# A fused two-layer network on one core: output biases as one-row products, mixture tables loaded with the attention, kept rows added in the mixture's last phase, decayed queries ahead of gathers

## Chip, cores and metric

The kernel runs on one core of a Trainium2 chip, in one launch. The metric is device microseconds; the time before is the median of three runs. Engines are PE (TensorE; PEld are its weight loads), DVE (VectorE), ACT (ScalarE), POOL (GpSimd) and SP (SyncE, which issues most DMAs).

## What is computed

The reference builds h, 8 sequences of 333 rows of 256 values, and passes it through four blocks, each added to h:

```python
h = concat(ssm_kernel(x), embedding(x_txt))              # 256 + 77 rows each
h = h + linear_attention(layernorm(h))                    # softmax over q and k, ln, @ Wo.T + bo
h = h + mixture(layernorm(h))                             # 4 rounds: top 2 of 4 experts, cur = cur + out
h = h + retention(layernorm(h))                           # decayed scores, ln, gate, @ Wo + bo
h = h + experts(layernorm(h))                             # 1 of 16 experts, and a shared one
```

The mixture works on `cur`, the normalised rows: after four rounds `cur` itself is what is added to h. So h as it was before the layernorm, the "kept rows", has to be kept somewhere and added at the end.

## The kernel before

Rows are tiled by 111: h is one tile `[111, 24, 256]` in SBUF, three tiles for each of the eight sequences. Each stage is a block of its own; engines meet at a barrier at its end, and inside it each engine runs its own list in program order, with semaphores between the lists.

**`normalise` (L469)** turns h into `x_t` for the attention (n0) and the retention (n2), while SP loads the stage's inputs (`load_all`, L463), all on one semaphore. For n2 POOL gathers the first late rows beside it (`late.gather(0)`).

**`linear_attention` (L558).** DVE places scaled queries (`place_q`, L829), PE turns keys and queries, makes states and outputs for the eight sequences. After the second normalisation (`normal_row`, L877) each tile is turned (L711), scaled on ACT (L784), multiplied with `w_o` (L719, two fp32 products, four records in the trace) and added to h by DVE (`add_row`, L881), then its statistics are taken (L885). POOL adds the bias `b_o` to all of h at once (L635), after `k_max_ok`; DVE waits for it (`bias_added`) before the first `normal_row`. SP first zeroes four arrays in DRAM (L613, 15 MB), waits for the last output, then issues four loads of 2 MB of the mixture's weights (L618) and then six stores of four tiles of h each to `h_dram` (L621), each when its rows are ready. These are the kept rows.

**`recursive_mixture` (L921).** Its SP list starts with nine loads of tables and biases (L1033). The rows are in two groups of 12 tiles. An exchange makes gate products (L1125, L1134; the first waits for `gate_loaded`), chooses experts and places on DVE, and scatters the rows by expert (POOL, L1089). Eight phases follow, one group's round each, in 24 windows of 128 rows: SP loads a window of x (L1040), PE turns it (L1149) and multiplies it (L1162, L1171, L1180), SP stores y (L1044). In windows 4 to 9 of a phase the other group's rows are gathered back and added (`add_rows`). In the last phase, SP loads the kept rows of group 0 into the room of the gathered rows, at windows 11 (8 tiles) and 17 (4 tiles), and DVE adds them two tiles at a time and takes statistics (`finish_rows`, L1466):

```python
KEPT_LOADS = {TURN_AT + GB: (0, KEPT_ROOM), TURN_AT + GB + 6: (KEPT_ROOM, GT)}
```

SP issues such a load ahead of the window's x load, on the same queue.

**`retention` (L1570).** Group 1's last outputs are still to be gathered. `LateRows` (L1542) gathers them in four parts of six indirect DMAs (L1565) and holds the kept rows of group 1 (`late.kept`, one load of 1.3 MB, L1632). POOL's list:

```python
late.gather(1)
for n in range(2):
    add_kept(n)          # L1645, waits for kept_loaded
...
decay_rows(0)            # L1656, the queries times their decay
for n in range(2, LATE_B):
    late.gather(n)
    add_kept(n)
```

and then for each batch `decay_rows`, bias additions to h (`add_bias`, L1640) and the gate product (L1664). DVE joins the late rows (`join`, L2042 to L2050) after batches 0 to 2, after `kept_added`. PE's order over the eight batches is written out by hand; `outputs(b, 1)` (L1773) needs `q_d_ok`, and `last_product(b - 2, part)` (L1810) runs in batch b, DVE's `add` (L2030) behind it. The bank MISC is shared by the turned keys, states (L1759), means (L1789), variances (L1797) and the last product. All inputs are on one semaphore of ten loads, which every engine awaits first.

The shared and routed experts follow (`route_and_share`, `routed_experts`) and are not touched.

Of the kernel before, what the change touches and what calls it, by code (L numbers as in the profile page):

```python
# [6 lines left out]
F32 = mybir.dt.float32  # L7
# [11 lines left out]
CHUNK = S // 3  # L19
# [443 lines left out]
def load_all(sp, loads, loaded):  # L463
    for dst, src in loads:
# [4 lines left out]
def normalise(nc, name, src, dst_t, ident, ident_ready, loads, loaded, stats, n=NT, beside=None):  # L469

    with ExitStack() as ctx:
# [15 lines left out]
        @block.sync  # L487
        def _(sp):
            load_all(sp, loads, loaded)
# [50 lines left out]
class LinearInputs:  # L540

    def __init__(self, nc, io, ctx):
        def sb(name, shape):
# [9 lines left out]
        self.loads = [(self.w_qv, io["la_w_qv"]), (self.w_k, io["la_w_k"]), (self.b_qv, io["la_b_qv"]), (self.cols, io["la_cols"]),  # L553
                      (self.w_o, io["la_w_o"]), (self.b_o, io["la_b_o"]), (self.head_mask, io["head_mask"])]
        self.loaded = ctx.enter_context(nc.semaphore("la_loaded"))


def linear_attention(nc, io, h, h_stats, x_t, to_zero, h_dram, h_stored, room, w_room, w_loaded, inputs, ident, ident_ready):  # L558


    with ExitStack() as ctx:
# [31 lines left out]
        n_t_ok, o_mult, h_ok, bias_added = sem("n_t_ok"), sem("o_mult"), sem("h_ok"), sem("bias_added")  # L593
        k_inv_ok, zero_ok, zeroed = sem("k_inv_ok"), sem("zero_ok"), sem("zeroed")
        k_red, stats_ok, out_stats = sem("k_red"), sem("stats_ok"), sem("out_stats")
        zeros = sb("zeros", [128, D + 1])
        ps = ctx.enter_context(nc.psum_tensor("la_ps", [128, 8, 512], F32))
# [12 lines left out]
        def _(sp):  # L610
            sp.wait_ge(zero_ok, 1)
# [28 lines left out]
        def _(pe):  # L640
# [148 lines left out]
        def _(v):  # L789
# [84 lines left out]
            v.wait_ge(bias_added, 1)  # L874
# [46 lines left out]
def recursive_mixture(nc, io, h, h_stats, x_sorted, y_sorted, h_dram, h_stored, w_lo, w_loaded, place, weight, ident):  # L921

    with ExitStack() as ctx:
# [23 lines left out]
        w_g = sb("w_g", [128, KC, ROUNDS, EXPERTS])  # L947
        b_g = sb("b_g", [CHUNK, ROUNDS, EXPERTS])
        before = sb("before", [CHUNK, 2, EXPERTS, EXPERTS])
        early = sb("early", [CHUNK, CHUNK])  # L950
        ones = sb("ones", [CHUNK, CHUNK])
        numbers = sb("numbers", [CHUNK, NW])
        fills = sb("fills", [CHUNK, MOST])
        keep = sb("keep", [CHUNK, EXPERTS * GT])
# [18 lines left out]
        loaded, gate_loaded, bias_loaded = sem("loaded"), sem("gate_loaded"), sem("bias_loaded")  # L973
        ones_ok, dve, var_ready, root_done = sem("ones_ok"), sem("dve"), sem("var_ready"), sem("root_done")
        kept_loaded, w_hi_ok, w_lo_ok = sem("kept_loaded"), sem("w_hi_ok"), sem("w_lo_ok")
# [17 lines left out]
        KEPT_ROOM = 2 * RING  # L993
        kept = y_rows[:].rearrange("p r k d -> p (r k) d")
        KEPT_LOADS = {TURN_AT + GB: (0, KEPT_ROOM), TURN_AT + GB + 6: (KEPT_ROOM, GT)}
        KEPT_ADDS = {TURN_AT + GB + 2 + n + (2 if GU * n >= KEPT_ROOM else 0): GU * n for n in range(GB)}
        assert max(KEPT_ADDS) < NW
# [29 lines left out]
        def _(sp):  # L1027
            for dst, name in ((w_g, "mo_w_g"), (b_g, "mo_b_g"), (before, "before"), (early, "early"), (numbers, "mo_numbers"),
                              (keep, "mo_keep"), (fills, "mo_fills"), (b1, "mo_b1"), (b2, "mo_b2")):
                src = io[name]  # L1030
                if src.shape[0] == 1:
                    src = src.broadcast_to([dst.shape[0]] + list(src.shape[1:]))
                sp.dma_start(dst[:], src).then_inc(gate_loaded if dst is w_g else bias_loaded if dst in (b1, b2) else loaded, 16)  # L1033
# [81 lines left out]
        def _(pe):  # L1115
# [100 lines left out]
            pe.wait_ge(gate_loaded, 16)  # L1216
# [4 lines left out]
            pe.wait_ge(loaded, 16 * 6)  # L1221
# [1643 lines left out]
```

## Time and profile before

| what | value |
|---|---|
| runs | 2517.95, 2520.12, 2521.48 us; median 2520.12 |
| profiled execution | 2521.53 us, span 2519.7 |
| mean granted clock of TensorE | 0.92 |
| busy | PE 84%, PEld 72%, DVE 56%, ACT 35%, POOL 31% |
| DMA | 171.85 MB, 68 GB/s over the span |
| attention, with embedding's end | 150 to 365 us |
| mixture, up to its first window | 365 to 474 us |
| mixture, windows | 474 to 1867 us |
| retention, with its normalisation | 1867 to 2168 us |

Busy time by stage says where PE's work sets the pace and where a chain of waits does; the timeline by engine then shows each hole, with the idle time before an instruction and what released it in brackets. PEclk is the granted clock of TensorE: 1.00 is 2.4 GHz, 0.50 is 1.2 GHz. The DMA share is that of 16 engines.

### The profile page before, as it was taken

To read this page: it belongs to the slowest core of one execution; us is meant where nothing else is said; L and a number is where in the kernel's file an instruction comes from. 1 tells how busy PE (TensorE), PEld (TensorE's weight loads), DVE (VectorE), ACT (ScalarE), POOL (GpSimd) and SP (SyncE) were. 2 spreads that over 40 slices of the span, in tenths; PEclk is the share of its full clock that TensorE was granted. 3 is DMA by queue.
4 is the path that set the end of the run, shared out by engine and by line. 5 is a ranking of instruction groups with operands and counts; after the bars stand their busy time and mean duration, and the time that the engine had idled before them with its cause. 6 is when DMAs were issued, how large, how long until landed. Compare 5 with 4: busy or idle time off the path is not lost. (4 is left out here: it accounts for less than half of the span.)

```text
span 2519.7 us, 48022 instructions
## 1 busy us (share of the span) xinstructions
PE 2120.2 (84%) x14556; PEld 1801.8 (72%) x14557; DVE 1412.0 (56%) x2753; ACT 872.1 (35%) x1752; POOL 770.1 (31%) x599
## 2 busy tenths in 40 slices
PE   3068762499999999999999999999876788699898
PEld 1054652498989988989988989898764565589854
DVE  8976873255565554555655655656445766443322
ACT  1033442233333333333333333333232343253232
POOL 6001204305314523442353145233026111217232
PEclk9578885799999999999999999999888998699999
DMA  2007141213213322222232133223133000005232
GB/s 76 0 2 209 66 172 63 52 35 83 68 51 86 81 57 66 76 74 63 68 83 62 52 83 83 56 74 81 46 89 76 1 1 1 5 5 186 99 116 79
DMA packets 167675, 171.85 MB, mean 68 GB/s; under 512 B 74881, under 2 KB 151529, under 8 KB 165820
## 3 DMA queue, kind: packets, MB, share of 16 engines
q1 hardware_dynamic: 88794, 115.17, 14.5%
q0 software_dynamic: 78656, 53.66, 9.3%
q8 instruction: 143, 2.34, 0.4%
q14 instruction: 82, 0.67, 0.1%
HBM read 93.64 MB, written 75.65 MB: 67 GB/s over the span
## 5 line engine op out<-in xcount | busy, mean ns | idle before, releaser
L1180 PE MATMUL mo_ps<-mo_w_hi,mo_g_hi 128*128 x1536 | 467.1, 304 | 7.6 <-DVE mo_y L1457 7.5
L1449 DVE TENSOR_TENSOR mo_g_lo<-mo_ps,mo_g_hi 128x512 fp32r<-128x512 f32 x384 | 265.5, 691 | 369.0 <-ACT mo_g_hi L1260 368.9
L1089 POOL DMA_INDIRECT mx_sorted<-h,mo_place x192 | 276.6, 1441 | 571.9 <-issue 455.4
L1180 PE MATMUL mo_ps<-mo_w_lo,mo_g_hi 128*128 x1536 | 435.2, 283 | 0.0
L1180 PE MATMUL mo_ps<-mo_w_hi,mo_g_lo 128*128 x1536 | 434.7, 283 | 0.0
L1255 ACT ACTIVATE mo_g<-mo_g 128x512 f32<-128x512 f32 x384 | 242.7, 632 | 536.1 <-DVE mo_g L1444 533.6
L1444 DVE TENSOR_TENSOR mo_g<-mo_ps,mo_b 128x512 f32<-128x512 f32 x384 | 264.8, 690 | 221.9 <-PE mo_ps L1162 212.9
L1101 POOL DMA_INDIRECT mo_y_rows<-my_sorted,mo_place x168 | 230.7, 1373 | 369.0 <-issue 285.7
L1162 PE MATMUL mo_ps<-mo_w_hi,mo_x_hi 128*128 x768 | 306.3, 399 | 7.7 <-issue 6.6
L1162 PE MATMUL mo_ps<-mo_w_hi,mo_x_lo 128*128 x768 | 305.1, 397 | 0.0
L1162 PE MATMUL mo_ps<-mo_w_lo,mo_x_hi 128*128 x768 | 302.0, 393 | 0.0
L1180 PEld LDWEIGHTS mo_ps<-mo_w_hi,mo_g_hi 128*128 128x128 f32 x1536 | 293.8, 191 | 11.1 <-issue 10.5
L1180 PEld LDWEIGHTS mo_ps<-mo_w_hi,mo_g_lo 128*128 128x128 f32 x1536 | 294.5, 192 | 0.0
L1180 PEld LDWEIGHTS mo_ps<-mo_w_lo,mo_g_hi 128*128 128x128 f32 x1536 | 293.0, 191 | 0.0
L1171 PE MATMUL mo_ps<-ident,mo_g 128*128 128x128 f32 x1536 | 232.3, 274 | 0.8
L1260 ACT CAST mo_g_hi<-mo_ps 128x512 fp32r<-128x512 f32 x384 | 218.3, 568 | 0.4 <-PE mo_ps L1171 0.4
L1171 PEld LDWEIGHTS mo_ps<-ident,mo_g 128*128 128x128 f32 x1536 | 185.7, 141 | 29.3 <-issue 3.6
L1251 ACT CAST mo_x_hi<-mo_ps 128x256 fp32r<-128x256 f32 x192 | 71.6, 373 | 386.0 <-PE mo_ps L1149 386.0
L1162 PEld LDWEIGHTS mo_ps<-mo_w_lo,mo_x_hi 128*128 128x128 f32 x768 | 145.5, 189 | 33.5
L1162 PEld LDWEIGHTS mo_ps<-mo_w_hi,mo_x_hi 128*128 128x128 f32 x768 | 147.0, 191 | 27.0 <-issue 8.4
L1162 PEld LDWEIGHTS mo_ps<-mo_w_hi,mo_x_lo 128*128 128x128 f32 x768 | 147.0, 191 | 15.8
L1149 PE MATMUL mo_ps<-ident,mo_x 128*128 128x128 f32 x384 | 74.5, 276 | 78.9 <-DMA mo_x<-mx_sorted 78.9
(397 smaller groups left out, 3331.1 us busy)
## 6 DMA issues: line engine op xcount, KB each, us to landing
mo_x<-mx_sorted SPq DMA_DIRECT2D x192, 128.0 KB
my_sorted<-mo_y SPq DMA_DIRECT2D x192, 128.0 KB
mo_w_lo<-in_mo_w_dram SPq DMA_DIRECT2D x4, 2048.0 KB, 14.1
mx_sorted<-la_zeros SPq DMA_DIRECT2D x2, 3072.0 KB, 13.8
x_sorted<-la_zeros SPq DMA_DIRECT2D x1, 4626.0 KB, 34.7
ex_x<-x_sorted SPq DMA_DIRECT2D x36, 128.5 KB, 2.1
h_sorted<-la_zeros SPq DMA_DIRECT2D x1, 4608.0 KB, 38.0
ex_h_rows<-h_sorted SPq DMA_DIRECT2D x36, 128.0 KB, 2.0
```

The lines of the kernel that those rows point to most:

```text
L1089: gp.indirect_dma_start(x_sorted[grp], bass.IndirectOffsetOnAxis(ap=place[:, grp, k, t:t + 1].bitcast(U32), axis=0), row_of(grp, t), None) ...
L1101: gp.indirect_dma_start(y_rows[:, t % RING, k, :], None, y_sorted[grp], bass.IndirectOffsetOnAxis(ap=place[:, grp, k, t:t + 1].bitcast(U32 ...
L1149: mm = pe.transpose(ps[:, XT, 256 * s + WIN * k:256 * s + WIN * k + WIN], x[:, s, 128 * k:128 * k + 128], ident[:])
L1162: mm = pe.matmul(ps[:, HID + hf, :], xs[:, s, a, :], w1[part][:, ds(e, 1), a, at:at + HALF].rearrange("p o f -> p (o f)"), start=(a == 0 a ...
L1171: mm = pe.transpose(ps[:, TURN + hf, 128 * f:128 * f + 128], g[:, hf, 128 * f:128 * f + 128], ident[:])
L1180: mm = pe.matmul(ps[:, Y, 256 * s:256 * s + D], gs[:, hf, 128 * f:128 * f + 128], w2[part][:, ds(e, 1), HF * hf + f, :].rearrange("p o d - ...
L1251: nc.scalar.copy(x_hi[:, s].rearrange("p k t -> p (k t)"), ps[:, XT, 256 * s:256 * s + 256]).then_inc(x_hi_ok, 1)
L1255: nc.scalar.activation(g[:, hf, :], g[:, hf, :], ACT.Gelu_apprx_tanh).then_inc(gelu_ok, 1)
L1260: nc.scalar.copy(g_hi[:, hf, :], ps[:, TURN + hf, :]).then_inc(hi_ok, 1)
L1444: v.tensor_tensor(g[:, hf, :], ps[:, HID + hf, :], b1[:, ds(e, 1), HALF * hf:HALF * hf + HALF].rearrange("p o f -> p (o f)"), ALU.add).the ...
L1449: v.tensor_tensor(g_lo[:, hf, :], ps[:, TURN + hf, :], g_hi[:, hf, :].bitcast(F32), ALU.subtract).then_inc(lo_ok, 1)
```

## The change

1. Output biases are no longer added to h on POOL. In the attention and the retention the last product of a tile gets a third accumulating product, of a row of ones (111 columns) with the one-row bias. The waits for `bias_added` go.
2. The mixture's seven tables move into tiles that live across the attention; SP loads them at the attention's start, ahead of the zero fills. b1 and b2 are still loaded at the mixture's start.
3. In the attention SP issues one weight load before the stores of h and one after each of the first three stores, instead of all four ahead.
4. In the last phase all 24 tiles of kept rows are loaded, in twelve loads of two tiles at windows 11 to 22 with a ring of four, and added in windows 12 to 23; statistics are still taken for group 0 alone.
5. The retention has no kept rows left: `late.kept`, its load and `add_kept` go. POOL's `decay_rows(0)` stands ahead of gathers 1 to 3.
6. The retention's inputs are on two semaphores, four loads for the projections and six for the rest.

```diff
@@ linear_attention, SP
+            load_all(sp, next_loads)
             sp.wait_ge(zero_ok, 1)
...
-            for n in range(WPARTS):
+            def load_weights(n):
                 at = slice((W1N + W2N) // WPARTS * n, (W1N + W2N) // WPARTS * (n + 1))
                 sp.dma_start(w_room[:, at].bitcast(F32), io["mo_w"][:, at]).then_inc(w_loaded[n], 16)
+
+            load_weights(0)
             for n in range(NT // 4):
                 sp.wait_ge(h_ok, 4 * n + 4)
                 sp.dma_start(h_dram[:, 4 * n:4 * n + 4, :], h[:, 4 * n:4 * n + 4, :]).then_inc(h_stored[4 * n // GT], 16)
+                if n < WPARTS - 1:
+                    load_weights(n + 1)
@@ linear_attention, POOL
+            g.memset(ones[:], 1.0).then_inc(ones_ok, 1)
...
-            g.wait_ge(loaded, 16 * 7)
-            g.wait_ge(k_max_ok, 1)
-            g.tensor_tensor(h[:], h[:], b_o[:].unsqueeze(1).broadcast_to([CHUNK, NT, D]), ALU.add).then_inc(bias_added, 1)
@@ linear_attention, PE, project_row
-                    mm = pe.matmul(ps[0:CHUNK, RING + t % RING, 0:D], x_s[:, t % RING, k, :], w_o[:, k, :],
-                                   start=(k == 0), stop=(k == KC - 1))
-                mm.then_inc(o_mult, 1)
+                    pe.matmul(ps[0:CHUNK, RING + t % RING, 0:D], x_s[:, t % RING, k, :], w_o[:, k, :], start=(k == 0), stop=False)
+                pe.matmul(ps[0:CHUNK, RING + t % RING, 0:D], ones[0:1, :], b_o[0:1, :], start=False, stop=True).then_inc(o_mult, 1)
@@ linear_attention, DVE
-            v.wait_ge(bias_added, 1)
@@ recursive_mixture, SP
-            for dst, name in ((w_g, "mo_w_g"), (b_g, "mo_b_g"), (before, "before"), (early, "early"), (numbers, "mo_numbers"),
-                              (keep, "mo_keep"), (fills, "mo_fills"), (b1, "mo_b1"), (b2, "mo_b2")):
+            for dst, name in ((b1, "mo_b1"), (b2, "mo_b2")):
...
-                    if is_last(ph) and w in KEPT_LOADS:
-                        first, end = KEPT_LOADS[w]
+                    if is_last(ph) and 0 <= w - KEPT_AT < KEPT_N:
+                        n = w - KEPT_AT
                         sp.wait_ge(row_ok, (PHASES + 1) * GT)
-                        wait_if(sp, kept_added, first and first // GU)
-                        sp.dma_start(kept[:, 0:end - first, :], h_dram[:, first:end, :]).then_inc(kept_loaded, 16)
+                        wait_if(sp, kept_added, n - RING + 1)
+                        sp.dma_start(kept[:, n % RING * GU:n % RING * GU + GU, :], h_dram[:, n * GU:n * GU + GU, :]).then_inc(kept_loaded[n % RING], 16)
@@ recursive_mixture, DVE
-                def finish_rows(t):
...
+                def finish_rows(n):
+                    v.wait_ge(kept_loaded[n % RING], 16 * (n // RING + 1))
+                    v.wait_ge(row_ok, (PHASES + 1) * GT)
+                    if n == GB:
+                        v.wait_ge(scattered, PHASES * 16 * 2 * GT)
+                    part = h[:, n * GU:n * GU + GU, :]
+                    v.tensor_tensor(part, part, kept[:, n % RING * GU:n % RING * GU + GU, :], ALU.add).then_inc(kept_added, 1)
+                    if n < GB:
...
@@ retention, SP and POOL
-            sp.dma_start(late.kept, late.kept_dram).then_inc(kept_loaded, 16)
             sp.dma_start(next_raw, io["sh_w"]).then_inc(next_staged, 16)
...
             g.memset(v_pad[:], 0.0).then_inc(pad_ok, 1)
-            late.gather(1)
-            for n in range(2):
-                add_kept(n)
+            g.wait_ge(rest_loaded, REST_LOADED)
...
             decay_rows(0)
-            for n in range(2, LATE_B):
+            for n in range(1, LATE_B):
                 late.gather(n)
-                add_kept(n)
-            g.wait_ge(loaded, LOADED)
...
-                if b < 2:
-                    add_bias(2 * b)
-                    add_bias(2 * b + 1)
...
-                if 2 <= b < 2 + B - LATE_B:
-                    add_bias(b + 2)
@@ retention, PE, last_product
+                    mm = pe.matmul(ps[0:CHUNK, MISC, D * (j % 2):D * (j % 2) + D], ones[0:1, :], b_o[0:1, :], start=False, stop=True)
                 mm.then_inc(wo_mult, 1)
@@ retention, DVE
-                v.wait_ge(bias_added, b + 1)
...
-                v.wait_ge(kept_added, n + 1)
```

## Rows read from the trace of the kernel before

**Rows 1.** Windows by stage: us, busy of PE, PEld, DVE, ACT, POOL; PEclk, DMA share, GB/s
```profile
365.00:474.00 109.00, 16.72 (x80) 15.30 (x81) 31.21 (x74) 20.05 (x24) 49.74 (x24) 0.50 0.22 67
474.00:1867.00 1393.00, 1363.12 (x9361) 1236.38 (x9360) 779.01 (x1624) 518.86 (x1052) 457.56 (x336) 0.99 0.25 66
```
**Rows 2.** Timeline, attention: start us, us, instruction, [idle before, releaser]
```profile
279.05 13.95 DVE L829 TENSOR_TENSOR la_q_rows<-room,la_q_inv 111x384 f32<-111x384 f32 x2
279.29 13.30 POOL L635 TENSOR_TENSOR h<-h,la_b_o 111x6144 f32<-111x6144 f32 x1 [24.09 <-DVE la_k_max L823]
...
293.06 0.82 PE L677 MATMUL la_ps<-ident,la_q_rows 111*128 111x111 f32 x3 [11.08 <-DVE la_q_rows L829]
```
**Rows 3.** Timeline, end of the attention, DVE's last step and SP's last store
```profile
358.95 0.74 DVE L885 BATCH_NORM_STATS2 h_stats<-h 111x6 f32<-111x256 f32 x2
...
359.06 4.58 SPq L621 DMA_DIRECT2D h_rows<-h  x1
```
**Rows 4.** Timeline, start of the mixture, PE
```profile
383.38 1.00 PE L1125 MATMUL mo_ps<-ident,h 111*128 111x111 f32 x4 [13.78 <-DMA mo_w_g<-in_mo_w_g_dram]
```
**Rows 5.** Timeline, last phase: turns of x on PE, and one x load behind kept rows
```profile
1756.64 0.38 PE L1149 MATMUL mo_ps<-ident,mo_x 128*128 128x128 f32 x2
1757.34 0.38 SPq L1040 DMA_DIRECT2D mo_x<-mx_sorted  x1
1771.21 0.69 PE L1149 MATMUL mo_ps<-ident,mo_x 128*128 128x128 f32 x2 [7.66 <-DMA mo_x<-mx_sorted]
1779.85 0.38 PE L1149 MATMUL mo_ps<-ident,mo_x 128*128 128x128 f32 x2
...
1806.80 0.38 PE L1149 MATMUL mo_ps<-ident,mo_x 128*128 128x128 f32 x2
1817.23 0.69 PE L1149 MATMUL mo_ps<-ident,mo_x 128*128 128x128 f32 x2 [3.55 <-DMA mo_x<-mx_sorted]
1826.68 0.38 PE L1149 MATMUL mo_ps<-ident,mo_x 128*128 128x128 f32 x2
```
**Rows 6.** Timeline, retention, first batch: POOL's kept rows and PE's decayed queries
```profile
1915.27 3.56 POOL L1645 TENSOR_TENSOR h<-h,ex_w_gu 111x768 f32<-111x768 f32 x2 [19.25 <-DMA ex_w_gu<-h_rows]
...
1920.12 1.17 PE L1773 MATMUL re_ps<-re_q_d,re_state 128*128 128x111 f32 x4 [10.47 <-POOL re_q_d L1656]
```
**Rows 7.** Timeline, retention, second batch: a moment step, and PE's wait
```profile
1943.63 4.78 DVE L437 TENSOR_TENSOR ex_w_gu<-h_stats 111x6 f32<-111x6 f32 x1
...
1956.82 2.56 PE L1797 MATMUL re_ps<-re_sq,re_share 128*128 128x333 f32 x4 [8.57 <-DVE re_state L2002]
```
**Rows 8.** Timeline, attention, rows of h: two additions in a row; twelve last products
```profile
349.48 0.42 DVE L881 TENSOR_TENSOR h<-h,la_ps 111x256 f32<-111x256 f32 x1
...
350.53 0.42 DVE L881 TENSOR_TENSOR h<-h,la_ps 111x256 f32<-111x256 f32 x1
...
355.82 2.75 PE L719 MATMUL la_ps<-la_w_o,la_x_s 128*111 128x256 f32 x12
```
**Rows 9.** Timeline, retention: products with 32 rows of weights
```profile
2041.36 1.02 PE L1745 MATMUL re_ps<-re_q_h,re_k_t 32*111 32x222 f32 x16
```
**Rows 10.** Kept load alone; then an x load's issue and the end of its traffic
```profile
1761.00:1761.50 0.50, 0.50 (x6) 0.50 (x5) 0.13 (x1) 0.34 (x1) 0.00 (x0) 1.00 0.19 82
...
1780.16 0.43 SPq L1040 DMA_DIRECT2D mo_x<-mx_sorted  x1
...
1782.00:1782.50 0.50, 0.50 (x4) 0.41 (x4) 0.48 (x1) 0.00 (x0) 0.00 (x0) 1.00 0.00 0
```
**Rows 11.** Timeline, retention: two joins' first halves on DVE
```profile
1928.69 3.80 DVE L2042 SCALAR_TENSOR_TENSOR ex_w_gu<-ex_w_gu,mo_weight,h 111x256 f32<-111x256 f32 x3
...
1934.59 1.25 DVE L2042 SCALAR_TENSOR_TENSOR ex_w_gu<-ex_w_gu,mo_weight,h 111x256 f32<-111x256 f32 x3
```
**Rows 12.** Timeline, retention: DVE's wait for a last product; eight of its records late
```profile
2067.28 0.69 DVE L2030 TENSOR_TENSOR h<-h,re_ps 111x512 f32<-111x512 f32 x1 [3.12 <-PE re_ps L1810]
...
2159.55 3.75 PE L1810 MATMUL re_ps<-re_w_o,re_zg 128*111 128x256 f32 x8 [8.24 <-POOL re_zg L1664]
```

More of the change, by code:

```diff
@@ L460, in inverse_root, with load_all, normalise @@
     c.wait()
-def load_all(sp, loads, loaded):
-    for dst, src in loads:
+def load_all(sp, loads):
+    for dst, src, loaded in loads:
         shape = list(dst.shape)
         sp.dma_start(dst[:], src if list(src.shape) == shape else src.broadcast_to(shape)).then_inc(loaded, 16)
-def normalise(nc, name, src, dst_t, ident, ident_ready, loads, loaded, stats, n=NT, beside=None):
+def normalise(nc, name, src, dst_t, ident, ident_ready, loads, stats, n=NT, beside=None):
     with ExitStack() as ctx:
@@ L488, in _ @@
         def _(sp):
-            load_all(sp, loads, loaded)
+            load_all(sp, loads)
         if beside is not None:
@@ L552, in __init__, with sb, linear_attention @@
         self.head_mask = sb("head_mask", [128, 128])
-        self.loads = [(self.w_qv, io["la_w_qv"]), (self.w_k, io["la_w_k"]), (self.b_qv, io["la_b_qv"]), (self.cols, io["la_cols"]),
-                      (self.w_o, io["la_w_o"]), (self.b_o, io["la_b_o"]), (self.head_mask, io["head_mask"])]
         self.loaded = ctx.enter_context(nc.semaphore("la_loaded"))
-def linear_attention(nc, io, h, h_stats, x_t, to_zero, h_dram, h_stored, room, w_room, w_loaded, inputs, ident, ident_ready):
+        self.loads = [(dst, io[name], self.loaded) for dst, name in (
+            (self.w_qv, "la_w_qv"), (self.w_k, "la_w_k"), (self.b_qv, "la_b_qv"), (self.cols, "la_cols"), (self.w_o, "la_w_o"),
+            (self.b_o, "la_b_o"), (self.head_mask, "head_mask"))]
+class MixtureTables:
+    def __init__(self, nc, io, ctx):
+        def sb(name, shape):
+            return ctx.enter_context(nc.sbuf_tensor("mo_" + name, shape, F32))
+        self.w_g = sb("w_g", [128, KC, ROUNDS, EXPERTS])
+        self.b_g = sb("b_g", [CHUNK, ROUNDS, EXPERTS])
+        self.before = sb("before", [CHUNK, 2, EXPERTS, EXPERTS])
+        self.early = sb("early", [CHUNK, CHUNK])
+        self.numbers = sb("numbers", [CHUNK, NW])
+        self.fills = sb("fills", [CHUNK, MOST])
+        self.keep = sb("keep", [CHUNK, EXPERTS * GT])
+        self.loaded = ctx.enter_context(nc.semaphore("mo_tables_loaded"))
+        self.loads = [(dst, io[name], self.loaded) for dst, name in (
+            (self.w_g, "mo_w_g"), (self.b_g, "mo_b_g"), (self.before, "before"), (self.early, "early"), (self.numbers, "mo_numbers"),
+            (self.keep, "mo_keep"), (self.fills, "mo_fills"))]
+def linear_attention(nc, io, h, h_stats, x_t, to_zero, h_dram, h_stored, room, w_room, w_loaded, inputs, next_loads, ident, ident_ready):
     with ExitStack() as ctx:
@@ L596, in linear_attention @@
         zeros = sb("zeros", [128, D + 1])
+        ones = sb("ones", [1, CHUNK])
         ps = ctx.enter_context(nc.psum_tensor("la_ps", [128, 8, 512], F32))
@@ L946, in recursive_mixture @@
         x_f = sb("x_f", [128, GU, KC, CHUNK])
[L947 to L950, printed above, removed]
+        w_g, b_g, before, early, numbers, fills, keep = (given.w_g, given.b_g, given.before, given.early, given.numbers, given.fills,
+                                                         given.keep)
         ones = sb("ones", [CHUNK, CHUNK])
-        numbers = sb("numbers", [CHUNK, NW])
-        fills = sb("fills", [CHUNK, MOST])
-        keep = sb("keep", [CHUNK, EXPERTS * GT])
         lg = sb("lg", [CHUNK, GT, EXPERTS])
@@ L1215, in _ @@
             turn_rows(0, 0, 0)
-            pe.wait_ge(gate_loaded, 16)
+            pe.wait_ge(loaded, 16 * 7)
             for b in range(GB):
@@ L1220, in _ @@
                 logits(0, b, 0)
-            pe.wait_ge(loaded, 16 * 6)
             count(0)
@@ L1327, in choose @@
                 c = Chain(v, gate_dve, ex * STEPS)
-                v.wait_ge(loaded, 16 * 6)
+                v.wait_ge(loaded, 16 * 7)
                 by_pair = [CHUNK, GT, EXPERTS, EXPERTS]
@@ L1464, in phase @@
                 parts = iter(())
-                def finish_rows(t):
-                    n, room = t // GU, t % KEPT_ROOM
-                    v.wait_ge(kept_loaded, 16 * (1 + t // KEPT_ROOM))
-                    part = h[:, t:t + GU, :]
-                    v.tensor_tensor(part, part, kept[:, room:room + GU, :], ALU.add).then_inc(kept_added, 1)
-                    v.wait_ge(kept_added, n + 1)
-                    for k in range(t, t + GU):
-                        v.bn_stats(h_stats[:, k, :], h[:, k, :]).then_inc(stats_ok, 1)
+                def finish_rows(n):
[6 more added lines that the diff above has]
+                    if n < GB:
+                        v.wait_ge(kept_added, n + 1)
+                        for t in range(n * GU, n * GU + GU):
+                            v.bn_stats(h_stats[:, t, :], h[:, t, :]).then_inc(stats_ok, 1)
                 for w in range(NW):
@@ L1580, in retention @@
         decay_q, decay_k, causal, head_mask = inputs.decay_q, inputs.decay_k, inputs.causal, inputs.head_mask
-        loaded = inputs.loaded
+        loaded, rest_loaded = inputs.loaded, inputs.rest_loaded
+        ones = sb("ones", [1, CHUNK])
         b_q = sb("b_q", [128, KC, 2])
@@ L1967, in _ @@
             v.memset(share[:], 1 / D)
+            v.memset(ones[:], 1.0)
             v.wait_ge(loaded, LOADED)
@@ L2791, in build @@
             room = w_gu[:].rearrange("p e k f -> p (e k f)")
-            late = LateRows(nc, stage, room, mix_place, mix_weight, my_sorted[1], h_dram)
-            normalise(nc, "n2", h, x_t, ident, ident_ready, inputs.loads, inputs.loaded, h_stats[:, 0:GT, :], GT,
+            late = LateRows(nc, stage, room, mix_place, mix_weight, my_sorted[1])
+            normalise(nc, "n2", h, x_t, ident, ident_ready, inputs.loads, h_stats[:, 0:GT, :], GT,
                       lambda g: late.gather(0))
```

74 lines of the change are left out of this document (34 added, 40 removed).

## The prediction

> **What bounds the kernel now.** I read the busy time by stage first. In the mixture's steady stretch, 474 to 1867 us, PE is busy 98% of the time [rows 1]; an edit on another engine pays there only where it opens or closes a gap on PE. The stage ahead of it, 365 to 474 us, is the opposite: PE is busy 17 of 109 us at the half clock [rows 1], and the time is a chain of single steps. So I looked for the holes of PE and asked for each what ended it. There are five that the diff touches.
>
> First, at 281 us in the attention, DVE's first two products for q_rows take 13.95 us. POOL's addition of the output bias to all of h starts 0.24 us later and runs 13.30 us, and PE then has sat idle for 11.08 us [rows 2]. Second, DVE ends the attention at 359.69 us, but SP is still issuing the last store of h until 363.64 us [rows 3]. Third, the gate's products wait 13.78 us for `mo_w_g`, which is issued only when the mixture begins, behind those stores [rows 4]. Fourth, in the last phase PE waits 7.66 and 3.55 us for a window of x that lies behind the two big loads of kept rows [rows 5]. Fifth, in the retention PE waits 10.47 us for decayed queries that stand on POOL behind two additions of kept rows, which themselves waited 19.25 us for their load [rows 6], and 8.57 us for a DVE that POOL's additions hold up [rows 7].
>
> **The sum**, against the profiled execution's own 2521.5 us (1.8 above its span, 1.4 above the median of the three runs).
>
> **1. Bias addition off POOL in the attention.** PE's 11.1 us wait goes [rows 2]. Late next is PE's own work: DVE's following step needs the keys' transposes, which are done before the wait begins. The clock had fallen in a 2.5 us gap before this, so I count nothing more for it: -11.1. Bounds -9.5 and -13.
>
> **2. One-row products in the attention.** 24 tiles get one fp32 product of 256 columns, two records each. No row shows one with a single row of weights. Twelve records of 256 columns with 128 rows take 2.75 us, 0.23 each less the drain, so 0.217 [rows 8]; sixteen of 222 columns with 32 rows take 1.02 us, 0.064 each, but four of those run side by side [rows 9]. The new product has 256 columns and follows products that fill the array, so I take the first: 48 x 0.217 = +10.4; the lower bound is 48 x 0.064 = +3.1. It is on the path: rows of h leave one per 1.06 us, which is what six PE records of this loop add up to (4 x 0.217 + 2 x 0.095) [rows 8], and DVE, busy 1.06 too, is then no longer the limit. The Trainium skill (TensorE: Matmul & The Clock Gate, section Part 2: What happens when you issue a matmul) says weight loading and streaming go by columns and that the number of rows doesn't matter; by it the sum would be the upper value. The rows can't show it.
>
> **3. The store queue.** The stores follow the rows, now 1.5 us apart, and three quarters of the weights go between them on SP. A transfer of 111 rows keeps a share of 0.19, three of 16 engines, at 82 GB/s [rows 10], so a store of 444 KB takes 5.5 to 5.7 us and six of them 34; a weight part adds 4.9 us to those three. SP was held 4.58 us at the last store because about three stores were still queued. The same rule puts SP's end at about 360.6 where DVE's comes at 359.0 (359.7 - 11.1 + 10.4). The attention thus ends 3.0 us sooner. Bounds: 0 (SP held as long as before) and -5. The weights land some 15 us later than before but ahead of their first use, in the split after the places; the first half's stores, on which the rows of group 0 wait, land about 8 us ahead. The seven table loads go on SP ahead of the zero fills, 0.4 us of issue each: 3 us on a queue whose next user comes 60 us after those fills have landed, so nothing. What is queued behind is the fills alone.
>
> **4. Tables loaded early.** -13.8 [rows 4]. PE runs its six gate steps on, DVE's choice and the scatters follow without another transfer; b1 and b2 stay in the mixture and are needed 80 us later. Bounds -10 and -13.8.
>
> **5. Kept rows.** Turns of x stand 6.73 us apart in an undisturbed window. The first load makes two windows last 23.21 us (1756.64 to 1779.85) instead of 13.46, the second 19.88 (1806.80 to 1826.68) [rows 5]: 9.75 + 6.42 = 16.2 us, of which 11.2 are waits and the rest the half clock after them. Now twelve loads of 222 KB, one a window. An x load alone is through 1.84 us after its issue [rows 10]; three engines need 2.8 us for 222 KB at 82 GB/s, and the issue itself costs SP 0.36: about 5.0 us against the 6.1 that an x load has (1757.34 to PE's need at 1763.5) [rows 5, 10]. Pieces are 2 KB instead of 8 or 4, and the second load was some 1.5 us slower than this working, so a few windows may wait; I leave 2 us for that: -14.2. Bounds -16.2 and -2 (1 us in each window). The six more additions on DVE, 0.7 us each in windows where DVE is busy 56%, are covered by PE [rows 1].
>
> **6. Retention.** The decayed queries go ahead of gathers and need no kept rows. The 10.5 us wait goes [rows 6], and 2.1 us with it, which is what the halved clock added to a 7.66 us wait above [rows 5]: -12.6. Gather 1 now starts after the queries, 4.5 us later, and gathers 2 and 3 follow: eighteen issues of 1.68 us from 1890.8 to 1921. DVE joins group 1 at about 1916, 15 us after its gather is issued; decayed queries of batch 1 come at 1922 and are needed near 1937. Both covered; if not, up to 5 us return. The first join's half took 3.80 us beside POOL's addition and 1.25 without: -2.5 [rows 11]. A moment step of six elements took 4.78 us beside POOL's additions and PE then waited 8.57 [rows 7]; with a little clock, -9.6. Together -24.7. Bounds -14 and -28. The Trainium skill (SBUF — State Buffer, section Who interferes with whom) makes the port that DVE and GpSimd share an exclusive lock for a whole instruction; by it one decay product of 0.6 us may still hold DVE where the additions did, which lies within the bound.
>
> **7. One-row products in the retention.** Six batches inside the loop get 6 records each: 36 x 0.217 = 7.8. Two fall into the tail, at the half clock, where eight records take 3.75 us: 12 x 0.47 = 5.6. DVE stands idle 3.12 us for such a product before its addition [rows 12], and PE later waits for DVE, so all of it is on the path: +13.4. Bounds +3 and +13.4. The additions removed from POOL in batches 2 to 5 delayed nobody. Loads split in two semaphores: nothing, since all ten had landed when the block began.
>
> Sum: -3.0 - 13.8 - 14.2 - 24.7 + 13.4 = -42.3, or 2479.2; less the 1.4 that the profiled run lies above the median, **2478 us**.
>
> **Rivals.**
> *A. The twelve loads become the bound (slower), 4%.* Place: every window from 11 to 22 of the last phase. Without part 5 the sum is -28.1, with all of its waits gone -44.3. To eat that, each window must lose 3.7 us, about 2 us of waiting and the clock after it (3.55 of waiting cost 6.42) [rows 5]. That is the case when 222 KB take over 5.9 us, under 38 GB/s. If each window loses what the second load lost, the kernel takes 2520 - 44 + 77 = 2553 us. Against it: 82 GB/s in this very stretch [rows 10].
> *B. Small pieces pay a little in each window, 16%.* At 50 GB/s a load takes 4.5 us, the x load comes 0.6 us late, and twelve windows lose 0.6 to 1.1 us: 7 to 13 us of the 16.2 go, 2486 us. The second load's unexplained 1.5 us speak for it. The Trainium skill (DMA: Bandwidth & Descriptors, section Rules for kernel authors) wants transfers of 1 MiB or more and small ones merged, which is against this edit; by it B is the likelier case.
> *C. The retention's waits move instead of going, 15%.* PE takes DVE's next step late, or the gathers arrive late for the joins: half of 24.7 is lost, 2490 us. For it: that stage's PE waits on DVE at many places.
> *D. The attention's part doesn't do what it says, 8%:* the interleaved queue holds SP longer than before and the weights or stores come late: 3 us are not won and 5 lost, 2486 us.
> The forecast keeps 57%.
>
> **Numbers.** About 0.2% is what a measurement of this kernel can tell from no change. Range 2463 (parts 3, 5 and 6 at their lower ends give 2470, one-row products at less than my price the rest) to 2498 (B with C). Faster 95%, same 1%, slower 4%.
>
> **What would show it.** Right: DVE's q_rows steps all near 0.55 us; rows of h 1.5 us apart; no wait before the second gate transpose and PE's first product near 457 instead of 474; turns of x 6.7 us apart from window 11 on; PE waiting for decayed queries not at all, and the loop of the retention 1.3 us longer per batch. Wrong: a wait for x in each of the last twelve windows, one-row products at a third of my price, or SP leaving the attention later than 363 us.

## The result, and the profile after

The change makes the kernel slower: 2533.9 us against 2519.7 (medians of six runs each), a ratio of 1.0053 with a 95% interval of 1.0039 to 1.0066. The forecast was 2478. So some 14 us were lost where 42 were to be won, and 56 us have to be found. The profiled execution of after took 2537.0 us, with a span of 2535.2.

The first step is to find the stage. I laid both traces side by side at events that both have, and took the difference of the stretches between them. The starts are those of the profiles' records; the last column is what the prediction's terms gave for the stretch.

| from, to | before | after | difference | forecast |
|---|---|---|---|---|
| start, first weight load on SP | 326.01 | 312.95 | -13.1 | -11.1 |
| to the mixture's first transfer | 38.77 | 88.79 | **+50.0** | +8.1 |
| to the first turn of x | 106.6 | 93.4 | -13.2 | -13.8 |
| to the last turn of x | 1375.6 | 1362.8 | -12.8 | -14.2 |
| to the retention's first variances | 109.8 | 87.4 | -22.4 | -24.7 |
| to the next stage's first transfer | 211.9 | 235.4 | **+23.5** | +13.4 |
| to the end (untouched) | 351.0 | 354.5 | +3.5 | 0 |

Four rows came within 2.3 us of their forecast, and the untouched end differs by 3.5, which is what two executions differ by (it takes 350.4 to 354.5 us in the fourteen traces of this case). Two rows are wrong, and both hold the one-row bias products: the attention's loop over the rows, by 42 us, and the loop of the retention, by 10.

First what did come. In the attention the two q_rows steps take 1.02 us together instead of 13.95, and PE's wait of 11.08 [rows 2] has no counterpart. In the retention PE goes from projections straight to the decayed queries (10.47 us of waiting before [rows 6]), a join's first half takes 1.26 us (3.80 and 1.25 before [rows 11]), and a moment step 0.16 us (4.78 before [rows 7]). The lines are from the timeline of after; their columns are start us, us, and the instruction.

```profile
279.98 1.02 DVE L853 TENSOR_TENSOR la_q_rows<-room,la_q_inv 111x384 f32<-111x384 f32 x2
...
405.59 0.97 PE L1138 MATMUL mo_ps<-ident,h 111*128 111x111 f32 x4 [5.89 <-DVE h L1319]
407.29 0.97 PE L1138 MATMUL mo_ps<-ident,h 111*128 111x111 f32 x4 [0.73 <-issue]
408.05 1.15 PE L1147 MATMUL mo_ps<-mo_w_g,mo_x_f 128*111 128x4 f32 x6
...
1916.23 3.53 PE L1694 MATMUL re_ps<-x_t,re_w 128*128 128x333 f32 x12
1919.59 0.59 PE L1770 MATMUL re_ps<-re_q_d,re_state 128*128 128x111 f32 x4
...
1925.63 1.26 DVE L2041 SCALAR_TENSOR_TENSOR ex_w_gu<-ex_w_gu,mo_weight,h 111x256 f32<-111x256 f32 x3
...
1938.76 0.16 DVE L437 TENSOR_TENSOR ex_w_gu<-h_stats 111x6 f32<-111x6 f32 x1
```

The second turn for the gate starts 1.7 us after the first, where 13.78 us of waiting for the gate's weights stood before [rows 4].

The kept rows, too, behave as foreseen. SP's queue in the last phase issues y, kept rows and x in each window; the stores of y stand 6.73, 7.10 and 6.72 us apart, and PE waits for x once in that phase, for 0.3 us (7.66 and 3.55 us before [rows 5]).

```profile
1782.56 0.32 SPq L1057 DMA_DIRECT2D my_sorted<-mo_y  x1
1782.93 0.31 SPq L1066 DMA_DIRECT2D mo_y_rows<-h_rows  x1
1783.28 0.38 SPq L1053 DMA_DIRECT2D mo_x<-mx_sorted  x1
1789.29 0.32 SPq L1057 DMA_DIRECT2D my_sorted<-mo_y  x1
...
1796.39 0.32 SPq L1057 DMA_DIRECT2D my_sorted<-mo_y  x1
...
1803.11 0.32 SPq L1057 DMA_DIRECT2D my_sorted<-mo_y  x1
```

Now the loop that went wrong. These are windows of 8 us of after, with busy us (and instructions) of PE, PEld, DVE, ACT and POOL, then PEclk, the DMA share and GB/s:

```profile
328.00:336.00 8.00, 8.00 (x20) 4.16 (x20) 2.19 (x7) 1.56 (x4) 0.00 (x0) 0.50 0.25 62
336.00:344.00 8.00, 8.00 (x21) 4.60 (x22) 3.21 (x9) 2.25 (x6) 0.00 (x0) 0.50 0.58 236
...
384.00:392.00 8.00, 8.00 (x20) 4.24 (x19) 1.66 (x5) 2.28 (x6) 0.00 (x0) 0.50 0.10 25
```

The same loop before, in its second window of 8 us:

```profile
336.00:344.00 8.00, 8.00 (x47) 6.45 (x46) 8.00 (x24) 6.05 (x16) 0.00 (x0) 1.00 1.00 426
```

PE is called busy in both. But in before it finishes 47 records in 8 us at a granted clock of 1.00 (2.4 GHz), in after only 20 or 21 at 0.50 (1.2 GHz), and the clock stays at 0.50 through all 24 tiles. DVE, busy all the time before, now stands still for most of it. The share of busy time hides this completely; the count of records and PEclk show it. One tile of after, in the timeline:

```profile
344.90 0.44 PEld L744 LDWEIGHTS la_ps<-la_b_o,la_ones 1*111 1x111 f32 x2 [0.68 <-issue]
344.90 1.19 PE L744 MATMUL la_ps<-la_b_o,la_ones 1*111 1x256 f32 x2
346.02 0.29 PEld L735 LDWEIGHTS la_ps<-ident,la_out 111*128 111x128 f32 x2 [0.67 <-issue]
346.02 0.63 PE L735 MATMUL la_ps<-ident,la_out 111*128 111x111 f32 x2
346.13 0.42 DVE L904 TENSOR_TENSOR h<-h,la_ps 111x256 f32<-111x256 f32 x1 [2.31 <-PE la_ps L744]
346.26 1.35 PEld L743 LDWEIGHTS la_ps<-la_w_o,la_x_s 128*111 128x111 f32 x4
346.45 1.91 PE L743 MATMUL la_ps<-la_w_o,la_x_s 128*111 128x256 f32 x4
```

Two things are to be seen. The next tile's one-row product starts at 348.29, so a tile takes 3.38 us (1.06 before [rows 8], 1.49 forecast). And the weight loads are idle for 0.68 us ahead of the one-row weights and again for 0.67 ahead of the transpose's weights behind them, with "issue" as the reason, which is a wait for nothing that the profile shows. No such pause stands between the other products of the tile.

The trace of before had the same sign, and the prediction did not price it. Around the sixteen 32-row records that it took for its lower bound [rows 9], the weight loads of the retention stand idle too, before and behind, at 2.4 GHz:

```profile
2041.35 0.66 PEld L1745 LDWEIGHTS re_ps<-re_q_h,re_k_t 32*111 32x111 f32 x16 [0.17 <-issue]
2042.30 0.52 PEld L1759 LDWEIGHTS re_ps<-re_v_pad,re_k_rows 111*128 111x128 f32 x4 [0.29 <-issue]
```

It is a hint and no more: in that stage some groups of 111 and 128 rows have idle times of 0.31 to 0.35 us as well.

### The profile page after: what moved, and what is told of

The parts are those of the page before. It is cut to its first block and busy times, and to the rows that moved or that the text cites. A ratio compares the mean times of both kernels' runs of the same rounds, so it can differ in the third digit from the quotient of the medians.

```text
span 2535.2 us, 48217 instructions
## 1 busy us (share of the span) xinstructions
PE 2196.6 (87%) x14652; PEld 1827.0 (72%) x14653; DVE 1384.8 (55%) x2760; ACT 865.6 (34%) x1752; POOL 736.5 (29%) x587
```

## The experiments

The theory: a product with one row of weights, placed between products with 111 or 128, brings a pause on either side; this costs time itself and goes with a clock that stays at 1.2 GHz in that loop. The rivals: another part of the change (the order of stores and weights), or simply one more product per tile, or its place in the accumulation. All kernels below were compared with before on the same chip; the changed kernel was at 2533.9 in its own comparison. The medians of before lie between 2519.7 and 2521.2 us in all of them, so times of different comparisons can be set side by side to within some 2 us.

### Without the attention's bias

```diff
-                    pe.matmul(..., x_s[:, t % RING, k, :], w_o[:, k, :], start=(k == 0), stop=False)
-                pe.matmul(..., ones[0:1, :], b_o[0:1, :], start=False, stop=True).then_inc(o_mult, 1)
+                    mm = pe.matmul(..., x_s[:, t % RING, k, :], w_o[:, k, :], start=(k == 0), stop=(k == KC - 1))
+                mm.then_inc(o_mult, 1)
```

> The changed kernel without the attention's output bias (left out of the result; the loop's one-row products are gone, the retention's stay). Theory (the one-row product is what holds TensorE at 1.2 GHz and adds its own time): the rows of h leave 1.06 us apart as before, the granted clock is 1.00 in the loop, the loop takes 25 us instead of 81, and the time is 2534 - 56 = 2478 us. Rival (the order of stores and weights on SP, or the stall ahead of the loop, holds the clock low): the granted clock stays at 0.50, a tile costs about 3.38 - 1.33 = 2.05 us, and the time is 2534 - 32 = 2502 us.

Measured: 2491.2 us, ratio 0.9888 (0.9872 to 0.9905). The windows of the loop:

```profile
328.00:336.00 8.00, 8.00 (x48) 6.50 (x47) 8.00 (x24) 5.79 (x16) 0.00 (x0) 1.00 1.00 403
```

The clock and the 48 records are back with everything else of the change in place, so neither the order on SP nor the stall ahead of the loop holds the clock. But only 43 of the 56 us came back. The loop's first and last statistics of h lie 22.9 us apart (73.9 in after), 51 us less; the rest was given back at once, on SP's queue. The timeline of this kernel:

```profile
334.39 6.39 SPq L640 DMA_DIRECT2D mo_w_lo<-in_mo_w_dram  x1
340.82 20.20 SPq L645 DMA_DIRECT2D h_rows<-h  x3
362.16 6.13 SPq L1046 DMA_DIRECT2D mo_b<-in_mo_b_dram  x2
...
362.63 0.15 DVE L1308 MEMSET mo_ones<- 111x111 f32 x1 [15.59 <-PEq L88]
```

With a fast loop the last three stores of h need 20.20 us to be issued, behind three weight loads of 2 MB, and every engine waits for SP at the end of the block; DVE stands 15.59 us. A slow loop had hidden that. This is where the third step of the prediction was wrong as well: the interleaving ends SP at 361, 14 us behind DVE, and not 1.6. (This loop is faster than the one forecast; at the pace forecast, in the next run, it is 5.8 us.)

### The bias over 111 rows instead of one

```diff
-        ones = sb("ones", [1, CHUNK])            # memset to 1.0
+        ones = sb("ones", [CHUNK, CHUNK])        # memset to 1 / CHUNK
-                pe.matmul(..., ones[0:1, :], b_o[0:1, :], start=False, stop=True)
+                pe.matmul(..., ones[:], b_o[:], start=False, stop=True)
```

> The same bias in the attention as a product over 111 rows: weights of 1/111 in [111, 111], b_o in all its 111 rows; same columns, same count of records. Theory (the single row is what costs): the product is two records of 0.22 us without idle time before them, the granted clock is 1.00, a tile takes 1.49 us, and the time is 2534 - 24 x 1.89 = 2489 us. Rival (any product more per tile, or its dependence on the order, does it): rows of h stay 3.38 us apart, clock 0.50, and the time stays at 2534 us.

Measured: 2496.1 us, 0.9908 (0.9890 to 0.9926). The same number of products, the same columns, the same place, and 38 us less than the changed kernel. The expectation had 45: DVE ends the loop at 359.3 us, SP only at 365.1. A window and a tile of it:

```profile
336.00:344.00 8.00, 8.00 (x45) 6.54 (x44) 5.74 (x16) 4.05 (x11) 0.00 (x0) 1.00 0.76 284
```

```profile
330.90 0.39 PEld L744 LDWEIGHTS la_ps<-la_b_o,la_ones 111*111 111x111 f32 x2
330.92 0.42 DVE L908 BATCH_NORM_STATS2 h_stats<-h 111x6 f32<-111x256 f32 x1
331.11 0.60 PE L744 MATMUL la_ps<-la_b_o,la_ones 111*111 111x256 f32 x2
331.33 0.35 PEld L735 LDWEIGHTS la_ps<-ident,la_out 111*128 111x128 f32 x2
```

No pause ahead of the weights, full clock, and the products stand 1.49 us apart (331.11, 332.60): to the digit what the prediction's second term said of a tile. The weights start 0.21 us ahead of their product (330.90 and 331.11), while the product before still runs (330.25 to 331.28); with one row they started together with it (344.90 both). Why a load of few rows is not made early, no run shows. The price per column was right; that the rows don't matter was not.

### Thirty-two rows

```diff
-        ones = sb("ones", [1, CHUNK])            # 1.0; ones[0:1, :], b_o[0:1, :]
+        ones = sb("ones", [32, CHUNK])           # 1 / 32; ones[:], b_o[0:32, :]
```

> The attention's bias product over 32 rows (1/32 each), all else as in the changed kernel. Theory 1 (what costs is a product of far fewer rows than its neighbours, with idle time at the change): tiles 3.38 us apart at 1.2 GHz as with one row, 2534 us. Theory 2 (the share of the array in use counts, one row is only its extreme): between, a tile of 1.5 to 3.4 us, some 2496 to 2534 us. Theory 3 (a single row alone is special): 2496 us as with 111 rows.

Measured: 2531.2 us, 1.0046 (1.0029 to 1.0062): as with one row. A tile of it, and a window:

```profile
345.91 0.45 PEld L744 LDWEIGHTS la_ps<-la_b_o,la_ones 32*111 32x111 f32 x2 [0.68 <-issue]
345.91 1.19 PE L744 MATMUL la_ps<-la_b_o,la_ones 32*111 32x256 f32 x2
347.03 0.29 PEld L735 LDWEIGHTS la_ps<-ident,la_out 111*128 111x128 f32 x2 [0.68 <-issue]
```

```profile
344.00:352.00 8.00, 8.00 (x21) 4.59 (x20) 2.98 (x9) 2.33 (x6) 0.00 (x0) 0.50 0.49 171
```

So it isn't the single row. 32 rows among products of 111 and 128 give the same pauses; 111 among 128 give none. Where between 32 and 111 it turns was not tried, nor whether it is the low number or the change of it that counts: no run has low-row products alone.

### The one-row product first

```diff
+                pe.matmul(..., ones[0:1, :], b_o[0:1, :], start=True, stop=False)
                 for k in range(KC):
-                    pe.matmul(..., start=(k == 0), stop=False)
-                pe.matmul(..., ones[0:1, :], b_o[0:1, :], start=False, stop=True).then_inc(o_mult, 1)
+                    mm = pe.matmul(..., start=False, stop=(k == KC - 1))
```

> The attention's one-row product as the first of the three that fill the bank instead of the last, all else as in the changed kernel. Theory: nothing changes, since the idle time of 0.67 us stands ahead of the one-row weights and behind them wherever they are: 2534 us, tiles 3.38 us apart. Rival (the cost is the wait of the last product for the accumulation ahead of it): tiles of 2.5 us or less, 2510 us.

Measured: 2535.0 us, 1.0058 (1.0036 to 1.0079), PEclk 0.50 again. The place in the accumulation is not the cause. The details differ: tiles stand 3.47 us apart and not 3.38, and behind the transposes the one-row weights have 0.27 us of idle time ahead of them, still 0.68 behind.

### One-row products in every second tile

```diff
+                if t % 2 == 0:
                     pe.matmul(..., ones[0:1, :], b_o[0:1, :], start=False, stop=True)
```

> The changed kernel with the attention's one-row product in every second tile only (the odd tiles' bias is left out of the result). What the low clock costs apart from the product: if the clock climbs to 2.4 GHz with half the pauses, a product costs 0.8 us as in the retention, the loop takes 24 x 1.06 + 12 x 0.8 = 35 us, 2491 + 10 = 2501 us. If it stays at 1.2 GHz: 24 x 2.05 + 12 x 1.33 = 65 us, 2491 + 40 less the 12 us that the queue of SP hid there, some 2520 us.

Measured: 2497.9 us, 0.9901 (0.9884 to 0.9917). The windows show the clock climb and stay:

```profile
320.00:328.00 8.00, 8.00 (x21) 4.39 (x19) 1.83 (x5) 2.27 (x7) 0.00 (x0) 0.50 0.01 2
328.00:336.00 8.00, 8.00 (x34) 5.55 (x34) 4.96 (x14) 3.41 (x9) 0.00 (x0) 0.80 0.52 176
336.00:344.00 8.00, 8.00 (x40) 5.17 (x39) 5.87 (x18) 4.39 (x12) 0.00 (x0) 1.00 0.91 352
```

At full clock the pauses are half as long:

```profile
340.40 0.26 PEld L746 LDWEIGHTS la_ps<-la_b_o,la_ones 1*111 1x111 f32 x2 [0.35 <-issue]
340.40 0.68 PE L746 MATMUL la_ps<-la_b_o,la_ones 1*111 1x256 f32 x2
341.01 0.20 PEld L735 LDWEIGHTS la_ps<-ident,la_out 111*128 111x128 f32 x2 [0.35 <-issue]
...
343.27 0.68 PE L746 MATMUL la_ps<-la_b_o,la_ones 1*111 1x256 f32 x2
```

Two tiles take 2.87 us (340.40 to 343.27), 0.75 more than two tiles of 1.06. That splits the loss. A one-row product costs 0.75 us at 2.4 GHz where its columns alone cost 0.43 (1.49 less 1.06). At that price the loop would take 24 x 1.81 = 43 us; it takes 24 x 3.38 = 81. The other 38 us go with the clock. At full clock the two pauses together cost 0.32 us (0.75 less 0.43) and not 0.70, so part of that idle time lies beside running products. Halving the products saved 36 us in all, though these gave back some of it on SP's queue. What holds the clock down, the pauses or so few rows at work, these runs do not separate: each low-row product came with its pauses.

### The retention: no bias, and 111 rows

The same two edits in `last_product`, the attention as changed.

> The changed kernel without the retention's output bias (left out of the result), the attention as in the changed kernel. Theory: from variances to variances the batches take 27.3 us as before instead of 30.0, the last two batches' tail 20.8 us instead of 28.8, and the time is 2534 - 19 - 8 = 2507 us. Rival (the longer batches come from the moved decayed queries or the later gathers, and the product costs only the forecast 13.4): 2520 us.

> The retention's bias as a product over 111 rows, the attention as in the changed kernel. Theory (the single row is what costs): 0.43 us more per tile than with no product at 2.4 GHz and 0.9 at 1.2 GHz, 18 x 0.43 + 6 x 0.9 = 13 us, so 2507 + 13 = 2520 us. Rival (the row count does not matter): 2534 us.

Measured: 2516.0 us without the product, 0.9978 (0.9966 to 0.9989), and 2521.2 with 111 rows, 0.9980 (0.9944 to 1.0016). The first is a miss by 9 us, the second came out as expected; one of its ten runs was at 2485 us, 36 below the others, hence the wide interval, and no trace shows where that one gained. (36 us is close to the 38 that go with the clock in the attention's loop, which is unchanged here; that its clock climbed in this one execution is a guess.) Against after, whose run is in another comparison, that is -18 and -13 us: 24 one-row products cost some 18 us and 24 of 111 rows some 5. The starts of the variance products, first and last, show the loop alone, in after, without the bias, and with 111 rows:

```profile
L1794 PE MATMUL re_ps<-re_sq,re_share x32: 441/518/895, 1945.3 to 2155.2; 128*128 128x333 f32 x32
```

```profile
L1794 PE MATMUL re_ps<-re_sq,re_share x32: 441/631/894, 1947.5 to 2141.1; 128*128 128x333 f32 x32
```

```profile
L1794 PE MATMUL re_ps<-re_sq,re_share x32: 441/446/762, 1947.5 to 2147.8; 128*128 128x333 f32 x32
```

The 18 products within that stretch make it 16.3 us longer with one row (209.9 against 193.6) and 6.7 longer with 111 rows: 0.91 and 0.37 us each, against 0.43 forecast. After's stretch is at the long end: the five other versions with one-row products here take 206.5 to 209.9 us, so 0.72 to 0.91 each. In after the clock is 0.89 to 1.00 in the seven stretches of 30 us from 1910 to 2120, so it hardly adds to the cost; behind that it is at 0.66 and 0.50. The miss by 9 us: the batches went from 30.0 to 27.7 us and not to 27.3, and the tail from the last variances to the next stage's first transfer from 25.5 to 19.8, which is 5.7 us and not 8; the median gained some 4 us less than these traces.

### A version without bias products

POOL had waited 31 us for TensorE in the attention's projection loop (31.1 in 20 waits), so the bias can go there, one row of h behind each copy; in the retention the same behind each gate.

```diff
                     g.tensor_copy(x_s[:, p], x_t[:, :, ds(t * CHUNK, CHUNK)]).then_inc(x_copied, 1)
+                    g.tensor_tensor(h[:, ds(t, 1), :], h[:, ds(t, 1), :], b_o[:].unsqueeze(1), ALU.add).then_inc(bias_added, 1)
```

> A candidate: neither stage has a bias product. POOL adds the attention's bias one row of h at a time, in the projection loop, behind each copy of x (POOL waited 31 us there for TensorE), and the retention's in single rows behind each gate, after the gathers. Theory: each addition of 0.55 us lies beside TensorE's work; the attention is as in the run without its bias (2491 us) and the retention as in the run without its bias (another 18 us less), with at most 3 us for the pieces: 2474 us. Rival (the pieces hold the port that DVE shares, as the single 13.3 us piece of before did): 24 x 0.55 = 13 us come back in each stage that DVE bounds, 2490 us or more.

Measured: 2470.1 us, 0.9805 (0.9788 to 0.9821). The pieces take longer than I had put, 0.73 us, and still lie beside other work:

```profile
L659 POOL TENSOR_TENSOR h<-h,la_b_o 111x256 f32 x24 | 17.4, 726 | 0.0
L1673 POOL TENSOR_TENSOR h<-h,re_b_o 111x256 f32<-111x256 f32 x24 | 17.1, 743 | 0.0
```

6144 elements a partition in front of DVE's q_rows cost 11 us; the same elements in 24 pieces during the projections cost 1.2 us at most (that loop of products lasts 45.3 to 46.4 us in the three traces read with them, 45.2 and 45.3 in two without). Size and place changed together, so which of them matters is not shown.

Then the stores first, and three of the four weight loads behind the last of them:

```diff
-                if n < WPARTS - 1:
-                    load_weights(n + 1)
+            for n in range(1, WPARTS):
+                load_weights(n)
```

> The same with SP's order changed: weight load 0 ahead of the loop as now, then the six stores of h, and weight loads 1 to 3 only after the last store. In the run without the attention's bias the loop ended at 347 and the next stage's first instruction ran at 362.6, because SP's stores were queued behind the weight loads (the last three took 20.2 us to issue). Theory: those 15 us go, since the weights are first read at 388: 2474 - 13 = 2461 us. Rival (the stores are slow by themselves, or the weights become the next wait): 2474 us.

Measured: 2461.4 us, 0.9771 (0.9755 to 0.9787), the lowest median of all. The number came out, the saving did not: it is 8.7 us and not 13, from a start that was 4 us lower than put. On SP, the mixture's first load comes at 355.14 instead of 366.55, of which 4.6 us lie ahead of this edit (the first weight load stands at 312.83 here, at 317.47 in the version before):

```profile
326.01 21.00 SPq L644 DMA_DIRECT2D h_rows<-h  x6
347.06 6.98 SPq L639 DMA_DIRECT2D mo_w_lo<-in_mo_w_dram  x3
355.14 1.56 SPq L1046 DMA_DIRECT2D mo_b<-in_mo_b_dram  x2
```

The last weight load moved on into the mixture's queue gave nothing clear:

> The candidate with POOL's single rows and the later weight loads, and weight load 3 moved on into the mixture's SP queue, between b1 and b2. Theory: in the run before, the three loads behind the stores took 6.98 us to issue and DVE idled 8.2 us at the stage's start; about 6 us of that go: 2461 - 6 = 2455 us. Rival (something else ends the stage): 2461 us.

Measured: 2462.0 us, 0.9762 (0.9746 to 0.9778). The block ended 3.0 us sooner (352.12 against 355.14, with its loop 0.6 us ahead), and at the first turn of x it is still 3.0 us ahead (445.4 against 448.4); at the last turn 0.8 us are left (1805.4 against 1806.2). The ratios differ by 0.0009, with intervals that overlap.

### Two of the change's own parts, undone

Both from the 2461 us version, so that the low clock doesn't blur them.

```diff
-            decay_rows(0)
             for n in range(1, LATE_B):
                 late.gather(n)
+            decay_rows(0)
```

> The 2461 us candidate with the first decayed queries put back behind POOL's gathers. Forecast by the prediction's sixth term: TensorE waits for them again, +12.6 us, 2474 us. Rival (the wait is partly covered by DVE's joins, which come later in this order of work): +2 to +6 us, 2465 us.

Measured: 2468.4 us, 0.9792 (0.9775 to 0.9808), 7 us more. PE's wait is back, but shorter than the 10.47 of before [rows 6], which fits that the additions of kept rows no longer stand there too:

```profile
1876.60 1.17 PE L1775 MATMUL re_ps<-re_q_d,re_state 128*128 128x111 f32 x4 [8.51 <-POOL re_q_d L1659]
```

And the tables loaded in the mixture again:

```diff
-            load_all(sp, next_loads)      # attention, SP, ahead of the zero fills
+            load_all(sp, given.loads)     # mixture, SP, ahead of b1 and b2
```

> The same candidate with the mixture's seven tables loaded where they were before, at the mixture's start on SP. Forecast by the prediction's fourth term: TensorE waits for the tables again, +13.8 us, 2475 us. Rival (weight loads 1 to 3 are now ahead of them on the queue, so the tables come later than before): +20 us or more.

Measured: 2482.0 us, 0.9845 (0.9828 to 0.9861), 20.6 us more, as the rival had it: three weight loads now fill the queue in front, and two tables take 20 us to be issued. Loading the tables early is worth more, the more the stage before leaves on the queue.

```profile
355.57 8.43 SPq L466 DMA_DIRECT2D mo_before<-in_before_dram  x1
364.04 11.59 SPq L466 DMA_DIRECT2D mo_early<-in_early_dram  x1
```

The loads of kept rows were not undone by themselves; for them there is only the stretch of the trace (-12.8 in after; 1356 to 1363 us for that stretch in the twelve other versions, 1375.6 before).

## Why the prediction was wrong

Most of its sum held, and the direction failed on one term: with that product over 111 rows the kernel is at 2496.1 us, faster than before. The 18 us that this still lacks of the forecast are in steps 3 and 7 and in small misses.

**Step 2 is the one that failed.** It priced the one-row product by its columns, 0.217 us a record, and took the worse of two bounds, +10.4 us. The loop took some 56 us more (24 x 2.32), and the stretch came out 42 over its forecast. The bound's rows were well chosen for streaming: a 111-row product costs exactly that. What it left out is that a product of far fewer rows than its neighbours comes with two pauses, and that with one in each tile of this short loop the clock stays at half. The 24 products cost 24 x 0.75 = 18 us themselves, an estimate from the run with half of them, and some 38 go with the clock. That an upper bound can be too low because the whole loop, and not the new instruction, changes its price was not among the rivals; the slower rival had been put on the loads of kept rows, where nothing happened. The rule of the Trainium skill that I had weighed there (TensorE: Matmul & The Clock Gate, Part 2: What happens when you issue a matmul) says that rows don't matter. The runs with 111 rows agree with it for the streaming; the runs with 1 and with 32 rows, 35 to 38 us slower with the same columns, do not, and the measurement decides.

**Step 7** has the same fault, smaller: 18 us by the run without the product, 13.4 forecast. With 111 rows it is 5: per product in the loop nearly as forecast (0.37 us for 0.43), but in the tail the six cost 1.0 us (20.8 against 19.8) where the prediction had put 5.6 on the path. One row there cost 5.7; that this meets the 5.6 is luck.

**Step 1** was right (-13.1 for -11.1). The prediction counted nothing for the clock, because it had fallen in a 2.51 us gap ahead of the wait; in after the same gap of 2.51 us left it at 1.00, where before had 0.50 from 282 to 294 us and 0.58 from 294 to 298. **Step 3** can't be read from after, where the slow loop gave SP all the time it wanted. The run with 111 rows has the pace that was forecast, and DVE ends at 359.3 us (359.0 forecast), but SP at 365.1 and not 360.6: 5.8 us behind instead of 1.6. In the faster loop without the bias it is 14. The prediction had added 4.9 us for each weight load to a queue of stores; with the weight loads behind the stores, SP's last store is issued 0.4 us before DVE's last step ends.

**Step 4** was right (-13.2 for -13.8), and **step 5** too by its stretch (-12.8 for -14.2), though its loads were not undone alone: neither rival about twelve small loads, by which one or several us would be lost in each window, came true. Here the Trainium skill's advice of 1 MiB or more a transfer for the most bandwidth (DMA: Bandwidth & Descriptors, Rules for kernel authors) did not decide: by that stretch, loads of 222 KB that fit between two x loads beat loads of 888 and 444 KB that don't.

**Step 6** was right as a sum (-22.4 for -24.7). Its part for the queries alone is 7 us by the run that undoes it, not 12.6; the rest of the stretch is worth more than I gave it, and which part of it was not tested. Part of the old wait belonged to the additions of kept rows, which the change took away as well.

Without its steps 2 and 7 and with the bias in small pieces on POOL, the kernel is at 2470, inside the forecast range.

## What to carry to other kernels

A product's price is not its columns alone. Keep the number of rows of weights like that of its neighbours: a bias spread over all 111 rows (1/111 in each) beat one row of ones by 38 us in one loop and by 13 in the other. Before adding anything to a short loop on TensorE, ask whether the clock survives it; read PEclk and the count of records per stretch, since busy shows 100% in both cases. And where a queue is shared, put what is needed at the end of the block ahead of what is needed later.

## What the runs showed of the hardware

- A product with 1 row of weights between products with 111 and 128: 0.35 us of idle weight loading ahead of it and behind it at 2.4 GHz, 0.68 at 1.2 GHz; with 32 rows, 0.68 at 1.2 GHz. None with 111 rows. At 2.4 GHz one such product cost 0.75 us in the attention's loop, 0.43 with 111 rows.
- With that in every tile, PEclk stayed at 0.50 through the loop's 80 us; in every second tile, it climbed to 1.00 within some 15 us.
- Three weight loads of 2 MB ahead of them on SP's queue made three stores of 444 KB take 20.20 us to be issued.
- POOL's addition of 256 columns on 111 partitions took 0.73 us, and 24 of them during TensorE's projections delayed nothing that the time shows.
